# Two reorderings in a software-pipelined GNN kernel: the scaled sum ahead of the tanh on ACT, the shift and the residual's statistics ahead of the mean's low part on VectorE

**Trace summary.** How to read it: one execution, slowest core, us unless ns; L and a number is a source line. 1 busy time by engine, 2 the same in 40 slices (tenths; PEclk the granted TensorE clock), 3 DMA queues, 4 the chain that set the end, 5 groups by cost and what they waited for, 6 DMA issues and landing times.

```text
span 3430.3 us, 90152 instructions
## 1 busy us (share of the span) xinstructions
PE 3355.9 (98%) x22746; PEld 2992.2 (87%) x22747; DVE 3057.0 (89%) x10198; ACT 2363.8 (69%) x5982; POOL 2678.5 (78%) x3189
## 2 busy tenths in 40 slices
PE   6999999999899999999999999999999999999998
PEld 5888888888688888888888888888888888888887
DVE  6888888888589999999999999999999999999998
ACT  4666666666477777777777777777777777777776
POOL 3666666666578888888888888888888888888886
PEclk9999999999899999999999999999999999999999
DMA  5666666666434444444343444444434444444443
GB/s 173 238 239 237 234 239 240 234 239 242 167 116 123 125 124 124 123 125 126 121 127 122 127 120 127 121 127 121 127 121 127 121 126 125 123 125 124 127 121 88
DMA packets 271310, 517.69 MB, mean 151 GB/s; under 512 B 55334, under 2 KB 157766, under 8 KB 258856
## 3 DMA queue, kind: packets, MB, share of 16 engines
q1 hardware_dynamic: 214984, 414.38, 37.5%
q0 software_dynamic: 56288, 102.89, 9.7%
HBM read 311.44 MB, written 205.62 MB: 151 GB/s over the span
## 4 chain that ended last, share of the span: by engine, by line
PE 71%; DVE 1%; issue 0%; POOL 0%; ACT 0%; DMA 0%; SPq 0%; POOLq 0%; DVEq 0%; ACTq 0%
PE bank L932 47%; PE bank L989 5%; PE bank L981 3%; PE bank L966 3%; PE bank L967 3%; PE bank L976 3%; PE bank L995 3%; PE bank L919 2%; PE bank L998 1%; PE bank L921 1%; POOL sb_msg_l L1297 0%; DMA sb_part<-xa_rows 0%; DVE sb_xn L1155 0%; ACT sb_mh L1025 0%; DVE sb_stats L1160 0%
## 5 line engine op out<-in xcount | busy, mean ns | idle before, releaser
L1278 POOL DMA_INDIRECT sb_got<-xb_rows,sb_slot x782 | 779.4, 997 | 143.5 <-issue 129.2
L630 POOL DMA_INDIRECT edge_table<-sb_pay,sb_index x586 | 574.0, 980 | 196.4 <-issue 186.0
L932 PE MATMUL bank<-sb_whh,sb_xh 128*128 128x512 f32 (+1 forms) x3128 | 711.0, 349 | 0.0
L932 PE MATMUL bank<-sb_wc,sb_mh 128*128 128x512 f32 (+1 forms) x3128 | 682.1, 340 | 0.0
L1297 POOL TENSOR_TENSOR sb_msg_l<-sb_msg,sb_msg_h 128x512 fp32r<-128x512 f32 x391 | 564.1, 1443 | 85.2 <-ACT sb_msg L1041 81.8
L932 PEld LDWEIGHTS bank<-sb_wc,sb_mh 128*128 128x128 f32 x3128 | 507.3, 188 | 89.4
L932 PEld LDWEIGHTS bank<-sb_whh,sb_xh 128*128 128x128 f32 x3128 | 480.1, 190 | 35.7
L1072 ACT ACTIVATE sb_cand<-sb_cand_in 128x256 f32<-128x256 f32 x391 | 163.5, 418 | 399.3 <-DVE sb_cand_in L1143 399.3
L932 PE MATMUL bank<-sb_whh,sb_xl 128*128 128x512 f32 (+1 forms) x1564 | 402.6, 339 | 0.0
L932 PE MATMUL bank<-sb_wc,sb_ml 128*128 128x512 f32 (+1 forms) x1564 | 402.2, 338 | 0.0
L1025 ACT ACTIVATE sb_mh<-bank 128x384 fp32r<-128x384 f32 x391 | 192.2, 492 | 260.9 <-PE bank L989 260.9
(11 more groups left out here) (148 smaller groups left out, 9339.7 us busy)
## 6 DMA issues: line engine op xcount, KB each, us to landing
sb_part<-xa_rows SPq DMA_DIRECT2D x390, 256.0 KB, 3.0
xa_rows<-sb_parts SPq DMA_DIRECT2D x97, 1024.0 KB
sb_xs<-in_x_dram SPq DMA_DIRECT2D x390, 128.0 KB, 2.0
out_dram<-sb_out_sb SPq DMA_DIRECT2D x390, 128.0 KB
sb_x<-in_x_dram SPq DMA_DIRECT2D x97, 512.0 KB
xb_rows<-sb_rows SPq DMA_DIRECT2D x97, 512.0 KB
sb_got<-xb_rows,sb_slot POOLq DMA_INDIRECT x782
edge_table<-sb_pay,sb_index POOLq DMA_INDIRECT x586
```

The lines of the kernel that those rows point to most:

```text
L630: pool.indirect_dma_start(table, bass.IndirectOffsetOnAxis(ap=index[:, c % 2, n:n + 1], axis=0), pay[:, c % 2, n:n + 1], None, bounds_chec ...
L932: mm = nc.tensor.matmul(bank, left(k), right[:, k, a:z], start=first and n == 0, stop=last and n == 5, skip_group_check=put)
L1278: pool.indirect_dma_start(got[:, c % 3, r * D:(r + 1) * D], None, xb_rows, bass.IndirectOffsetOnAxis(ap=slot[:, (c // GROUP) % 2, r, c % G ...
```

**Starting point.**

| what | value |
|---|---|
| time, median of 3 runs | 3431.88 us (3431.1 to 3432.66) |
| the profiled execution: time, span | 3432.02 us, 3430.3 us |
| busy over the span: PE, PEld, DVE, ACT, POOL | 3355.9, 2992.2, 3057.0, 2363.8, 2678.5 us |
| busy from 1000 to 3400 us: PE, PEld, DVE, ACT, POOL | 2396.76, 2142.54, 2224.37, 1763.96, 2016.05 us |
| granted TensorE clock from 1000 to 3400 us | 1.00 |
| chain of work that ended last | PE 71% of the span, DVE 1%, all others 0% |

**Task.**

```python
h = jnp.concatenate([x[row], x[col]], axis=-1)
msgs = jax.nn.silu(h @ W1.T + b1) @ W2.T + b2
agg = segment_sum(msgs, row) / (cnt + 1e-08)
gi = agg @ w_ih.T + b_ih
gh = x @ w_hh.T + b_hh
r = sigmoid(i_r + h_r); z = sigmoid(i_z + h_z)
n = jnp.tanh(i_n + r * h_n)
x_new = (1.0 - z) * n + z * x
y = gamma * (x_new - mu) / jnp.sqrt(var + 1e-05) + beta
out = _layernorm(x + y)
```

**Patch.** ACT's list has the last two entries exchanged: `scale_sum` of the step's tile now stands ahead of `candidate` of the tile before. In VectorE's list `shift_row` and `residual_stats` now stand ahead of `mean_low`, where they stood behind it. No operation is added, removed or altered.

```diff
-  run(act, ((-1, mean_high), (1, x_high), (1, copy_sel_t), (0, silu), (-5, second_norm), (2, widen_sel), (0, put_n), (-1, gates), (-1, candidate), (0, scale_sum)), -2, NT + 5)
+  run(act, ((-1, mean_high), (1, x_high), (1, copy_sel_t), (0, silu), (-5, second_norm), (2, widen_sel), (0, put_n), (-1, gates), (0, scale_sum), (-1, candidate)), -2, NT + 5)
...
-  run(dve, ((-1, mean_low), (-5, shift_row), (-4, residual_stats), (-4, residual_stats_there),
+  run(dve, ((-5, shift_row), (-4, residual_stats), (-1, mean_low), (-4, residual_stats_there),
```

**Effect.** The kernel now needs 1.3% less time.

| | before | after |
|---|---|---|
| time, median of 3 runs | 3431.88 us | 3385.89 us (3385.47 to 3388.38) |
| ratio, 95% interval | | 0.9868 (0.9846 to 0.989) |
| span of the profiled execution | 3430.3 us | 3384.2 us |
| one tile of the last stage, from the counts of its instructions | 2400 us / 379 = 6.33 us | 2350 us / 377.5 = 6.23 us |

A forecast was written before the change was run, and what follows sets the result against it. The prediction took TensorE to bound the kernel from about 850 us on. Its one term, 0.035 us of TensorE's wait x 391 tiles = 14 us saved, gave 3418 us, range 3403 to 3433 us.

The forecast's parts named there:

- Which engine bounds the kernel: From about 850 us to the end: TensorE, one tile per about 6.33 us, while ACT and VectorE wait for it.
- The mechanism of ACT's half: TensorE's three transposes of the mean start on the scaled sum's arrival; with the sum first, it is done 0.2 us early.
- The size of that wait: Ahead of the transposes' first weight load: 0.03 to 0.04 us per tile, 14 us in all, at most 26 us.
- VectorE's half does nothing but fill a wait: Ahead of the mean's low part: shift and moments' first pass fill VectorE's wait (103.6 us), worth nothing in itself.
- The way to the other side: Later tanh delays GpSimd's difference and the messages' low part; TensorE waits 0.05 us per tile: plus 20 us; slower 0.07.

**Why the prediction missed, and what the gain is made of.**

**The main cause.** TensorE started its transposes of the mean when ACT's scaled sum arrived, and that came late because ACT waited for the tanh's input first. From the start of the weight loads ahead of them to the start of their own, 0.272 us went by before and 0.164 us after. The 0.108 us x 391 tiles are 42 us of the 46 us. The changed kernel with the sum delayed again by a useless copy of 256 columns shows it: the distance became 0.351 us, 73 us by the sum, and the time went from 3385.9 to 3459.4 us, by 73.5 us. The other 4 us are as much as VectorE's half gained alone (3428.1 against 3432.1 us), but that they have one cause is not shown. With that half alone the weight loads of the messages' low part start right behind its arrival (under 0.07 us) in 1% of the tiles instead of 18%, and the stretch to their start from that of the loads of the messages' high part is 0.011 us shorter; in the changed kernel the first holds too (2%), but that stretch is only 0.001 us shorter.

**Which engine bounds the kernel: right.** TensorE sets the pace, and a wait of ACT or VectorE is worth nothing by itself. VectorE's wait of 103.6 us was filled by its half alone, for 4 us, and in the changed kernel VectorE waits 182.4 us ahead of the reset gate instead.

**The mechanism of ACT's half: right.** The transposes waited for the scaled sum, and with the sum first it arrives 0.12 us sooner than needed.

**The size of that wait: the step that failed.** The prediction took it to be 0.03 to 0.04 us per tile and called 0.066 us, the idle time ahead of the loads, the upper bound. It was 0.108 us. The prediction counted from the recorded end of the loads ahead (2005.62) to the start of the late one (2005.66). But a load that waits for nothing starts before that recorded end: in the changed kernel at 2004.43, with the loads ahead recorded until 2004.47. Idle time as the profile counts it begins only after such an end, so it bounds nothing from above: the 0.066 us of recorded idle time and the 0.042 us by which a load that waits for nothing precedes that end are together the 0.108 us. The Trainium skill, "Perfetto Trace Analysis", section "Identifying the Most-Contended Engine", says that matmul busy time is not a good measure of how close TensorE is to its limit, and to use the share of its peak rate that the matmuls reach and the weight loads' busy share instead. For the loads the trace agrees: from 1000 us on TensorE is busy 2396.76 of 2400 us before (99.9%) and 2344.40 of 2350 us after (99.8%), while the weight loads' share rose from 2142.54 / 2400 = 89.3% to 2116.05 / 2350 = 90.0%.

**VectorE's half does nothing but fill a wait: wrong, a second step.** The prediction put it at nothing in its sum. Alone it is worth 4 us. But ACT's half alone, with VectorE in its old order, makes the kernel slower, 3539.0 us. GpSimd and some of VectorE's operations (the select, the new state, the residual) hold each other up: one of the two stands until the other is done. With ACT's half alone VectorE's residual runs into GpSimd's difference and the copy of the slots in every third tile, VectorE is late, and the select starts together with GpSimd's messages' low part and takes 1.24 us instead of 0.22 us. ACT waits for the select, and TensorE for ACT: ahead of the transposes 0.441 us go by instead of 0.164 us. With VectorE's half the select starts 0.3 to 0.4 us ahead of that operation in the worst third of the tiles and 0.86 us ahead in the others, and no select is held. The whole change with the select one place later in the list lost that lead and took 3502.5 us. That VectorE's earlier state moments let GpSimd reach its difference sooner, 0.39 us by one pair of steps, is read from the traces and was not tried alone.

**The way to the other side: not taken.** The later tanh was to hold up GpSimd's difference, at a price of 20 us; the prediction's sum had the tanh end well before the difference starts. It does release the difference now in 188 of 378 tiles, with 39.1 us of waits, but TensorE's waits for the messages' low part came to 5.5 us in 2350 us, against 3.2 us in 2400 us before.

**What to carry to other kernels.**

To size a wait on a pipelined engine, compare distances between starts with a tile or a kernel where the operation is known not to wait; the idle time behind a recorded end can hide a good third of it (0.042 of 0.108 us here). When one list is reordered, ask what every later operation now meets on the neighbouring engine: the same select some 0.4 us later cost 117 us here. Two halves of a change that look independent are worth timing apart, because one of them may only be paying for the other's safety.

**What the runs showed of the hardware that was not expected.**

- VectorE and GpSimd do not share what they contend for; one of them stands still. A select of 128 columns of float16 takes 0.22 us alone and 1.24 us where it meets GpSimd's 1.19 us operation, and each of the 116 held selects with ACT's half alone ended 0.05 to 0.06 us behind that; the new state, with two inputs in SBUF, takes 0.42 and 1.50 us. In the changed kernel, where the new state starts 0.07 to 0.09 us ahead, GpSimd's operation grows instead, from 1.19 us to 1.38 or 1.45 us, and the new state keeps its 0.42 us. An operation of VectorE with an input in PSUM, the low part of a node's row (L1112), kept its 0.42 us in 308 tiles of the changed kernel beside GpSimd's work. The Trainium skill, "SBUF — State Buffer", section "Who interferes with whom", states that the pair of ports that both use is an exclusive lock, for VectorE's instructions with two SBUF inputs or in a two-port mode, and that "Issue order, not op shape, decides who blocks." On the hold the traces agree. On the order the recorded starts do not decide: 105 of the 322 held new states are recorded 0.13 to 0.16 us ahead of GpSimd's operation and were held all the same, as were 59 of the 117 held selects with the select one place later, recorded up to 0.04 us ahead.
- A weight load that waited for ACT's scaled sum started 0.05 us behind its end in 83% of the tiles before, and 0.13 us behind it in every sixth.
- A copy of one column on ACT, recorded as 203 ns, put off the start of the next operation by only 0.109 us: the operation started 0.143 us behind the reciprocal instead of 0.034 us.
